# Attention step: large products in slot pairs of their own, preparation by blocks of heads

**Profiler page.** How to read it: one execution, slowest core, us unless ns; L and a number is a source line. 1 busy time by engine, 2 the same in 40 slices (tenths; PEclk the granted TensorE clock), 3 DMA queues, 4 the chain that set the end, 5 groups by cost and what they waited for, 6 DMA issues and landing times. The chain is left out here.

```text
span 1077.0 us, 20382 instructions
## 1 busy us (share of the span) xinstructions
PE 944.0 (88%) x7237; PEld 653.4 (61%) x7237; DVE 793.0 (74%) x1454; ACT 596.0 (55%) x1677; POOL 440.2 (41%) x802
## 2 busy tenths in 40 slices
PE   0777898989999998976758899999999999999995
PEld 0646676767776777653434566666666666666673
DVE  7888889898989898997665567657576665757554
ACT  0546878888888888887547764322332332333121
POOL 0001123232323232323147845847567484746420
PEclk9988999999999999998779999999999999999998
DMA  9689566666766656573049764435544543454000
GB/s 360 193 180 167 99 121 126 118 128 119 138 120 126 131 110 135 107 147 95 20 152 247 215 178 119 115 97 128 136 119 114 127 128 85 119 144 113 21 10 30
DMA packets 70869, 138.34 MB, mean 128 GB/s; under 512 B 5008, under 2 KB 41936, under 8 KB 65392
## 3 DMA queue, kind: packets, MB, share of 16 engines
q1 hardware_dynamic: 70768, 137.04, 54.3%
HBM read 103.38 MB, written 16.86 MB: 112 GB/s over the span
## 5 line engine op out<-in xcount | busy, mean ns | idle before, releaser
L575 ACT ACTIVATE probs<-ps_s,neg_bias 128x256 f32<-128x256 f32 x512 | 235.6, 473 | 73.6 <-DVE neg_bias L787 72.8
L1176 PE MATMUL ps_c<-w_qkv,prod_hi 128*128 128x512 f16 (+3 forms) x1024 | 216.7, 302 | 14.2 <-DVE gated L1390 7.8
L1325 POOL TENSOR_TENSOR prod_lo<-prod,prod_hi 128x1024 f16<-128x1024 f32 x64 | 140.0, 2192 | 147.0 <-ACT prod_hi L1259 120.8
L779 DVE TENSOR_REDUCE row_max<-ps_s 128x4 f32<-128x1024 f32 x128 | 156.2, 1220 | 48.8 <-PE ps_s L383 48.1
L394 PE MATMUL ps_p<-x_halves,w_qkv 128*128 128x256 f16 x1344 | 160.8, 277 | 11.4 <-DVE qk L793 11.4
L1219 PE MATMUL ps_h<-y_hi,w_qkv 128*128 128x256 f16 x704 | 158.4, 273 | 0.0
L1219 PE MATMUL ps_h<-y_lo,w_qkv 128*128 128x256 f16 x704 | 158.4, 273 | 0.0
L394 PEld LDWEIGHTS ps_p<-x_halves,w_qkv 128*128 128x128 f16 x1344 | 132.9, 99 | 31.6 <-DVE qk L793 13.9
L1176 PE MATMUL ps_c<-w_qkv,prod_lo 128*128 128x512 f16 (+3 forms) x512 | 148.0, 302 | 0.0
L1176 PEld LDWEIGHTS ps_c<-w_qkv,prod_hi 128*128 128x128 f16 x1024 | 99.4, 99 | 77.7 <-issue 13.4
L1427 DVE SCALAR_TENSOR_TENSOR g<-h,ffn_scal,ps_h 128x256 f32<-128x256 f32 x88 | 41.9, 477 | 133.2 <-ACT h L1290 133.2
(11 more groups left out here) (203 smaller groups left out, 1681.8 us busy)
## 6 DMA issues: line engine op xcount, KB each, us to landing
stack<-qk SPq DMA_DIRECT2D x84, 256.0 KB, 5.9
x_halves<-in_ctx_gate SPq DMA_DIRECT2D x16, 1024.0 KB, 9.2
xT<-in_ctx_gate SPq DMA_DIRECT2D x16, 1024.0 KB, 7.1
w_chunk<-in_wffn SPq DMA_DIRECT2D x8, 1056.0 KB, 10.4
toeplitz<-filt_halves_dram SPq DMA_DIRECT2D x8, 1024.0 KB
w_qkv<-toeplitz SPq DMA_DIRECT2D x32, 256.0 KB, 4.6
late_pieces<-in_wpieces SPq DMA_DIRECT2D x7, 768.0 KB, 5.8
stack<-in_xT SPq DMA_DIRECT2D x4, 1024.0 KB, 9.2
```

The costliest lines, as they stand in the source:

```text
L575: ins = act.activation(probs[:, slot % 4, w, s, :], ps_s[:, 2 * (slot % 2) + w, s, :], ACT.Exp, bias=neg_bias[:, slot % 2, w, s:s + 1], sc ...
L779: dve.tensor_reduce(row_max[:, hp], ps_s[:, 2 * hp:2 * hp + 2], AX, ALU.max).then_inc(max_done, 1)
L1176: ins = pe.matmul(ps_c[:, n % 2, mb * P:D], x[:, h % 2, cols].rearrange("p g i j -> p (g i j)"), toep[:, h % TOEP_SLOTS, half, 0:D - mb * ...
L1325: pool.tensor_tensor(prod_lo[:, h % 2, at], prod[:, h % 2, at], prod_hi[:, h % 2, at], ALU.subtract).then_inc(lo_ready, 1)
```

**Timings so far.**

- time, median of 3 (lowest to highest): 1081.09 us (1077.63 to 1081.28)
- profiled execution: time, span: 1078.76 us, 1077.0 us
- busy in the span: TensorE, VectorE, ScalarE, GpSimd: 944.0, 793.0, 596.0, 440.2 us
- 200 to 400 us (full steps): TensorE, VectorE, ScalarE busy: 185.53, 178.97, 167.57 us
- 40 to 60 us (preparation): TensorE, VectorE, ScalarE busy: 17.04, 16.04, 10.40 us
- granted TensorE clock, 60 to 70, 90 to 130, 200 to 400 us: 0.76, 0.88, 1.00

**Computes.**

```python
# x: (8, 256, 512)
q1, k1, q2, k2, v = (heads(x @ w.T) for w in (q1_w, k1_w, q2_w, k2_w, v_w))
attn1 = softmax(einsum('bhqd,bhkd->bhqk', q1, k1) / sqrt(32))
attn2 = softmax(einsum('bhqd,bhkd->bhqk', q2, k2) / sqrt(32))
out = einsum('bhqk,bhkd->bhqd', attn1 - lam * attn2, v)
x = layernorm(x + merge(out) @ o_w.T)
x = layernorm(x + convolution(x, L0_xattn_k, fside_S2_0, ctx_2048))   # 32 filters of length 512
x = layernorm(x + feed_forward(x, w1, w3, w2))                        # ternary weights
```

**Change tried.**

- The order in a full step: before, v at slots 9 and 1, the output projection at 5 and 7, the norm transposes at 13 and 15. Now v at 13 and 1, the output projection at 5 and 9, the transposes at 15 and, one step later, at 3. Residual, statistics, norm, sums and the splits of x follow to other slots. The last step keeps its old slots, and `o_hi` and `o_lo` get a fifth buffer.
- The preparation splits the q and k weights block by block, so that a pair waits for its block only, and has four q and k buffers (two of them lie in `mixedT`) in place of two.
- The maxima of the v and output weights are taken after the q and k work. The v weights are split at the end of the preparation and in slot 1 of the first step, the output weights in slots 6, 7, 10 and 11 of the first step, the low halves on GpSimd. Both v products of the first row move into the first step.
- The first sums of the feed-forward weights move from VectorE to ScalarE.
- The context chunks are loaded into tiles of their own, five issued ahead of the stack transfers; five of the eight maxima are taken in the first step, three in the second, and GpSimd makes the maximum over partitions, not TensorE. The stores of the Toeplitz table start one step later.

```diff
-O_SLOTS, RESID_SLOTS, STATS_SLOTS, Y1_SLOTS, YT_SLOTS = (5, 7), (6, 8), (7, 9), (11, 12), (13, 15)
-V_FIRST, V_SECOND = 9, 1
-SUM_SLOTS = (8, 10, 13)
-X_HI_SLOTS, X_LO_SLOTS = (9, 11), (12, 14)
+YT_LATE = 3
+SUM_SLOTS = (2, 9, 15)
+X_HI_SLOTS, X_LO_SLOTS = (5, 9), (8, 12)
-CTX_MAX_SLOTS = (0, 1, 2, 4, 5, 6, 8, 9)
+CTX_MAX_AT = ((0, 4), (0, 6), (0, 10), (0, 13), (0, 14), (1, 1), (1, 3), (1, 5))
+V_LO_SLOT, UNSCALE_SLOT = 1, 2
+OUT_HI_SLOTS, OUT_LO_SLOTS = (6, 10), (7, 11)
-    dict(project=p, attend=a, close=c) for p, a, c in
-    ((True, True, False), (True, True, True), (False, True, True)))
+    dict(project=p, close=c, v_own=vo, v_first=v, o=o, resid=r, stats=st, y1=y, yT=yt) for p, c, vo, v, o, r, st, y, yt in
+    ((True, False, {3: 0, 5: 1}, 9, (), (), (), (), ()),
+     (True, True, {1: 1}, 13, (5, 9), (6, 10), (7, 11), (13, 14), (15,)),
+     (False, True, {1: 1}, None, (5, 7), (6, 8), (7, 9), (11, 12), (13, 15))))
...
+        qk_early = mixedT[:].rearrange("p h k s -> p (h k s)").bitcast(F16).rearrange("p (b i w s) -> p b i w s", b=2, i=4, w=2)
+        qk_at = lambda blk: qk[:, blk] if blk < 2 else qk_early[:, blk - 2]
...
-            for c in range(3):
+            for c in range(5):
                 load_ctx(c)
+            sp.wait_ge(filt_lo_ready, 1)
+            sp.dma_start(d["filt_halves"].rearrange("a f n -> f a n"), filt_halves).then_inc(filt_stored, 16)
             for p in range(PAIRS):
...
-                    sp.dma_start(stack[HD * row:HD * row + HD, blk, :, :, w, :], qk[:, blk % 2, halves, w, :]).then_inc(stacked[blk], 16)
+                    sp.dma_start(stack[HD * row:HD * row + HD, blk, :, :, w, :], qk_at(blk)[:, halves, w, :]).then_inc(stacked[blk], 16)
+                if p == NBLK:
+                    for c in range(5, CTX_CHUNKS):
+                        load_ctx(c)
...
-            pe.wait_ge(t["w_lo_ready"], 6)
-            v_product(0, 0)
-            pe.wait_ge(qk_lo, PAIRS)
+            pe.wait_ge(qk_lo, PAIRS - 2)
...
-                if blk >= 2:
-                    act.wait_ge(stacked[blk - 2], 16 * COPIES * (w + 1))
-                act.copy(qk[:, blk % 2, 0:4:2, w, :], ps_s[:, p % 4]).then_inc(qk_hi, 1)
+                act.copy(qk_at(blk)[:, 0:4:2, w, :], ps_s[:, p % 4]).then_inc(qk_hi, 1)
...
+            act.wait_ge(chunk_loaded, 16)
+            for k in range(3):
+                act.activation(w_chunk[:, k, :], w_chunk[:, k, :], ACT.Abs, accum_out=t["w_sums"][:, 0, k:k + 1]).then_inc(chunk_summed, 1)
...
-            weight_lo(dve, t, staged(0), 0)
-            weight_lo(dve, t, staged(1), 1)
+            for blk in range(NBLK):
+                qk_weights(0, blk)
             scale_of(1)
+            qk_weights(1, 0)
+            pair_lo(0)
...
+            score_unscale()
+            pair_lo(4)
             weight_max(4)
             weight_max(5)
             dve.nop().then_inc(max_ready, 1)
...
             pair_lo(5)
-            dve.wait_ge(chunk_loaded, 16)
-            for k in range(3):
-                dve.tensor_reduce(t["w_sums"][:, 0:1, k:k + 1], w_chunk[:, k:k + 1, :].unsqueeze(1), AX, ALU.add,
-                                  apply_absolute_value=True).then_inc(chunk_summed, 1)
             split_x(1, 1, 0)
             split_x(1, 1, 1)
             pair_lo(6)
-            pair_lo(7)
-            dve.wait_ge(filt_stored, 16)
+            scale_of(2)
             steps(dve, step, drain)
```

More of the change, by code:

```diff
@@ L264, in lagging @@
             if slot >= lag:
-                return (b, slot - lag, par) if now["attend"] else None
+                return b, slot - lag, par
             return (b - 1, slot - lag + H, 1 - par) if now["close"] else None
@@ L279, in load_ctx @@
             def load_ctx(c):
-                wait(sp, cmax_done, c - 2)
+                if c:
+                    wait(sp, t["w_lo_ready"], part_count((c - 1) // 2, NBLK - 1))
                 sp.dma_start(ctx_chunk(c).rearrange("p (f n) -> p f n", f=4), d["ctxf"][4 * c:4 * c + 4].rearrange("f p n -> p f n"))\
-                  .then_inc(ctx_loaded[c % 3], 16)
+                  .then_inc(ctx_loaded[c], 16)
             def first_loads():
@@ L310, in step @@
                 for blk in range(NBLK):
-                    if now == FIRST and blk < 2:
-                        for c in ((3, 4, 5), (6, 7))[blk]:
-                            load_ctx(c)
                     if now == LAST and blk == 1:
                         first_loads()
-                    if now["attend"] and blk == 2:
+                    if blk == 2:
                         wait_alone(sp, resid_done, b * SB, passed)
@@ L329, in step @@
                             sp.dma_start(stack[HD * row:HD * row + HD, blk, :, :, :, :], qk[:, blk % 2, halves, :, :]).then_inc(stacked[blk], 16)
-                    if now["project"] and blk == TOEP_BLOCK:
-                        toeplitz(n)
+                    if (b, blk) in TOEP_AT:
+                        toeplitz(TOEP_AT[b, blk])
             def drain():
@@ L368, in v_product, with y1_transposes @@
                 ins.then_inc(v_done, 1)
+            def y1_transposes(q, k):
+                for c in range(2):
+                    for s in range(SB):
+                        ins = pe.matmul(ps_g[:, c * S + s * P:c * S + s * P + P],
+                                        y1[:, q % 2, s, (2 * k + c) * P:(2 * k + c + 1) * P], ident[:],
+                                        start=True, stop=True, is_transpose=True, skip_group_check=True)
+                ins.then_inc(yT_done, 1)
             def step(b, par, now):
@@ L371, in step @@
                 n, m = b + 1, b - 1
-                if now["project"]:
-                    pe.wait_ge(x_lo_ready, (n + 1) * 2)
                 for slot in range(H):
[L375 to L385, removed]
+                    blk, j = slot // PER_BLK, slot % PER_BLK
@@ new lines, in step @@
+                    if j == 0:
+                        pe.wait_ge(stacked[blk], stack_count(b))
+                    wait(pe, exp_done, b * H + slot - 1)
+                    if now == FIRST and slot == 1:
+                        pe.wait_ge(qk_lo, PAIRS)
+                    for w in range(2):
+                        for s in range(SB):
+                            ins = pe.matmul(ps_s[:, 2 * (slot % 2) + w, s, :], stack[:, blk, j, 0, w, s * P:s * P + P],
+                                            stack[:, blk, j, 1, w, :], start=True, stop=True)
@@ L386, in step @@
+                    ins.then_inc(scores_done, 1)
                     if now["project"] and slot % 2 == 0:
                         blk, w_at = slot // 4, slot % 4
-                        wait(pe, qk_lo, n * PAIRS + slot // 2)
+                        if slot == 0:
+                            pe.wait_ge(x_lo_ready, (n + 1) * 2)
+                        if n > 1 or slot > 0:
+                            pe.wait_ge(qk_lo, n * PAIRS + slot // 2)
                         for i in range(2):
@@ L396, in step @@
                         ins.then_inc(qk_done, 1)
-                    if now["project"] and slot == V_FIRST:
+                    if slot == now["v_first"]:
                         if now["close"]:
                             pe.wait_ge(resid_done, (m + 1) * SB)
-                        elif now["attend"]:
+                        else:
                             pe.wait_ge(v_ready, (b + 1) * SB)
                         v_product(1 - par, 0)
[L403 to L410, removed]
+                    if slot in now["v_own"]:
+                        s = now["v_own"][slot]
+                        if now == FIRST:
+                            pe.wait_ge(t["w_lo_ready"], QK_PARTS + 1)
+                        else:
+                            wait(pe, yT_ready, (m - 1) * 2 + 1)
+                        wait(pe, v_ready, b * SB + s)
+                        v_product(par, s)
+                    if slot == YT_LATE and m >= 1:
+                        pe.wait_ge(v_ready, (b + 1) * SB)
+                        y1_transposes(m - 1, 1)
+                    if slot in now["o"]:
+                        s = now["o"].index(slot)
                         if s == 1:
                             pe.wait_ge(resid_done, m * SB + 1)
-                        elif now["attend"]:
+                        else:
                             pe.wait_ge(v_ready, (b + 1) * SB)
-                        else:
-                            pe.wait_ge(yT_ready, m * 2)
+                            wait(pe, yT_ready, m * 2)
+                            pe.wait_ge(out_lo_ready, 2)
                         for c in range(KC):
@@ L420, in step @@
                             for k, (o, w) in enumerate(((o_hi, w_hi), (o_lo, w_hi), (o_hi, w_lo))):
-                                ins = pe.matmul(ps_g[:], o[:, c, s * P:s * P + P], w4(w, 5)[:, c, :],
+                                ins = pe.matmul(ps_g[:], o[:, o_at(m, c), s * P:s * P + P], w4(w, 5)[:, c, :],
```

(139 more changed lines are left out.)

133 lines of the change are left out of this document (61 added, 72 removed).

**After the run.** The edit cost 2.1% of the run time.

The changed kernel takes 1101.6 us (median of four, 1100.87 to 1105.28) against 1081.18 us before on the same chip: a ratio of 1.0207, 95% interval 1.0182 to 1.0232. It is slower by 20 us, where 22 us faster had been forecast.

What follows compares the result with a forecast made beforehand. In the full steps it saw neither TensorE nor VectorE always busy, with waits from uneven slots and the score, maximum, exponential, mix chain. 1081.1 - 9 (preparation, first step) - 13 (six full steps) = 1059 us, range 1046 to 1072 us.

Steps and rivals of the forecast that it cites:

- term for the full steps: Six full attention steps: spreading the large products over slot pairs wins back 2.2 us per step, 13 us in all.
- First scores at about 57 us, some 10 us earlier: Preparation: four q and k buffers end the conversions' wait and VectorE sheds work, so first scores come before 67.58 us.
- the 56 us of the forecast: Preparation: VectorE's remaining work, taken in order, ends near 56 us, and TensorE's eight products by then too.
- The first step about even: First attention step: takes the v conversion in but loses three of eight context maxima, so its length hardly changes.
- 2.2 us per step back from spreading the large products: Full steps of 56.9 us: two thirds of TensorE's 3.2 us wait per step goes; the chain's latency stays.
- The strongest way to the other side: Context loads hold first scores back, and the new order adds 2 us of waits per full step: 1093 us; slower 0.05.
- the 9 us for the preparation and the first step: Preparation and first step together: 9 us net gain, from first scores some 10 us earlier and a first step about even.

**Why the prediction was wrong.**

The main cause of the measured outcome is one line of the change that the prediction put at nothing: the sums of the feed-forward weights moved from slots 8, 10 and 13 of a step to 2, 9 and 15. The chunk they read is loaded at the start of the same step, and in slot 2 it has not landed. VectorE then stands 1.1 to 7.8 us in each of seven steps, 27.4 us in all, with its maxima of scores queued behind that wait, and the whole step waits with it. That line alone, in the kernel before, made it 21.4 us slower (1101.59 against 1080.23 us); taken back in the changed kernel it gave 24.4 us (1077.18 against 1101.6 us). With only the first of the three sums back, in slot 8, the kernel took 1076.54 us in one run, so it is the sum in slot 2 that costs.

The step of the prediction that failed is its term for the full steps, 13 us less: it counted waits that would go and none that the moved operations would bring, and of the waits it counted on, VectorE's hardly shrank and TensorE's in part came back at other places.

- First scores at about 57 us, some 10 us earlier: right in mechanism and nearly in size. They came at 59.02 us in place of 67.58. The waits for q and k buffers were gone, and VectorE and TensorE were done at 54.95 and 53.32 us, near the 56 us of the forecast. Part of it is that the first scores no longer wait for the low halves of the last two pairs, for which they had stood 2.87 us before; no run separates the two. What was missed is that the transfer into `stack` became the end of the chain: TensorE stood 5.69 us for it. The halves it brings were ready at 46.99 us, but the queue, still issuing the transfers of other pairs, sent it only from 50.86 us. In other executions of the same preparation this wait was 1.95 to 5.58 us. Four context loads go out ahead of these transfers and three behind the one that was waited for, but no run took them away, so how much of the wait is theirs was not tried.
- The first step about even: right, 60.28 us against 61.99.
- 2.2 us per step back from spreading the large products: wrong in size. With the sums put back the five steps that can be compared took 56.06 us each against 56.89, 0.83 us. The prediction took the waits of VectorE for scores and of TensorE for copies as unevenness that spreading removes. With the sums put back and GpSimd's reduction left out, VectorE's wait for scores still was 5.6 us in a step (5.7 before). Of TensorE's waits 2.0 us went (1.1 us for copies, 0.9 us for the q and k halves, a wait that the forecast did not name), and 1.2 us of new ones came, for the norm ahead of the transposes and for the low half of the attention's output: 0.8 us is what is left, and what the step won. The second and the last step grew by 2.2 and 1.9 us, so that the steps from the second on together won next to nothing. No run took the order of the products by itself, so what the other moves in the step gave or took of this stays open.
- Put at nothing as well: GpSimd's maximum of the context over partitions in the second step, named in the change as "GpSimd makes the maximum over partitions, not TensorE". The trace shows 0.38 us for it, and 15 us in which GpSimd did nothing else, and VectorE waited 9.2 us of them for a ratio. Leaving it out gave 10.5 us once the sums were back (1066.71 against 1077.18 us), and 9.4 us without that.
- The strongest way to the other side (context loads that hold the first scores back, 2 us of waits more in each full step): slower did come, with five steps 3.0 us longer each, but not by the order of the products, and the first scores came 8.6 us earlier all the same. The cause was a consumer moved ahead of the landing of its load.

Set out in the terms of the forecast, the measured times are 1080.2 us, less 13.5 us for all that helps, plus 10.5 us for the reduction and 24.4 us for the early sums: 1101.6 us. These terms are differences of the same times, so they add up by construction; that the two costs are real is shown by each being measured a second way (9.4 and 21.4 us). The forecast had 22 us for the first of these terms and nothing for the other two; of the 22, the 9 us for the preparation and the first step were there (9.7 and 2.0 us between the profiled executions), the 13 us for the steps were not.

The price of the sums could be read before, from the profile's page and two timelines of the kernel before:

```profile
w_chunk<-in_wffn SPq DMA_DIRECT2D x8, 1056.0 KB, 10.4
...
243.66 1.23 DVE L779 TENSOR_REDUCE row_max<-ps_s 128x4 f32<-128x1024 f32 x1 [0.50 <-PE ps_s L383]
...
245.44 0.60 SPq L309 DMA_DIRECT2D w_chunk<-in_wffn  x1
```

The load goes out 1.8 us behind the first maximum of scores of a step and takes 10.4 us to land, 12.2 us into the step. Slot 2 begins two slots of 3.6 us in, 7.1 us, and in the changed kernel VectorE came to the sum 9.0 us in. An estimate from these is a wait of some 3 us in every step with a load.

**What to carry to other kernels.**

When a change moves an operation in a fixed order, look for what feeds it and not only for the engine that has room: the place of a consumer is bounded by issue plus landing time of its load, and in a queue executed in order a wait of 4 us there holds everything behind it. Price every moved line, however small its busy time: here moving three sums of 0.88 us cost 24 us a run, and a reduction that shows as 0.38 us cost 10 us. And idle time on two engines that wait for each other is not room until it is known that the chain between them gets shorter.

**What the runs showed of the hardware.**

A GpSimd reduction over partitions placed among ordinary GpSimd operations cost 5.7 to 6.0 us ahead of it and 8.6 to 9.0 us behind it in which the profile shows nothing on that engine (5.84 and 8.78 us in the changed kernel); two in a row cost the same two gaps once. In the preparation, where GpSimd had stood 20.8 us before the reduction, 2.3 us lie from its start to VectorE's use of its result. That fits a price paid at the change between kinds of operation, and not for each reduction; what GpSimd does in the gaps no run shows.

The Trainium skill, GPSIMD Engine Reference, section 2.1 Instruction dispatch, states that the first call of a freshly loaded kernel costs about 6 us with no visible instruction. The gap ahead of the reduction, 5.84 us, is of that size, but the reduction had run three times in the preparation, so here it was not the first call; that code was being loaded again in the gap, no run shows. The longer gap behind it the page does not name. Section 4.1 Engine selection of the same page of the Trainium skill sends a reduction along partitions to GpSimd; here, in the middle of GpSimd's other work, it cost 10.5 us against leaving it out. What TensorE's way of the kernel before would have cost at that place was not measured.

TensorE's granted clock went with the waits. In the changed kernel TensorE was busy for only 0.88 us from 155 to 160 us, where GpSimd's 15 us end; from 160 to 170 us its granted clock was 0.50 to 0.51, the lower of its two levels (1.2 GHz), and four products of scores took 1.06 us in place of 0.60. From 175 us on it was 1.00 again. The same shows from 440 to 450 us (0.50), where TensorE was busy 0.25 us of the first five while VectorE stood for the chunk. With the reduction left out the clock was 1.00 from 130 to 200 us (0.93 in the changed kernel), and with the sums put back 1.00 from 400 to 460 us (0.91). What the lower clock itself cost of the time was not tried.
